# Four chained attention blocks on eight cores: the second block's norms applied to its products, its input transposed unscaled, and new orders on every engine

## Chip, cores and metric

One Trainium2 chip, all 8 NeuronCores. The same program runs on each core, for two of the sixteen sequences, with no traffic between cores. The metric is the device time of the slowest core in microseconds, lower is better.

## The reference, cut to what is computed

Per sequence: x is 256 x 256 (T x D), the context ctx is 120 x 256, 16 heads, all float32.

```
def rmsnorm(x, g): return x * rsqrt(mean(x * x, -1) + EPS) * g
# block 0: cross attention, 16 heads of 16
x = rmsnorm(x + attention(rmsnorm(x, g_q) @ Wq, rmsnorm(ctx, g_c) @ Wk, rmsnorm(ctx, g_c) @ Wv) @ Wo, g_out)
# block 1: each token looks at 3 context rows around its index
q = rmsnorm(x, gamma_q) @ Wq.T;  k, v = rmsnorm(ctx, gamma_kv) @ Wk.T, rmsnorm(ctx, gamma_kv) @ Wv.T
w = square(relu(q k / sqrt(hd))) where |key - index| <= 1;  x = x + (w / sum(w)) v @ Wo.T
# block 2: causal self attention (S), cross attention (C), feed-forward (F), each followed by a layer norm
x = ln(x + self_attention(x)) * g1 + b1;  y = ln(x + cross_attention(x, ctx)) * g2 + b2
x = ln(y + relu(y @ w1 + b1f) @ w2 + b2f) * g3 + b3
# block 3: cross attention with 16 heads of 64, then a layer norm without gains
out = ln(attention3(x, ctx, ctx) @ W_O + x)
```

## The kernel before

A core keeps everything in SBUF and works on its two sequences as slots 0 and 1, called a and b below. The work is cut into steps, written name.block.index (OUT.0.0 is the output product of block 0, xT.S.0 the transposition ahead of self attention). `ORDER` holds, for each slot, the list of its steps. `TURNS` holds, for each engine, how many steps it takes from slot a, then from slot b, and so on in turn: the two tables together fix the order of the instructions of each engine, by hand as it were, and each engine runs them strictly in that order. Semaphores between engines carry the data dependences. A step that an engine has no part in costs it nothing.

TensorE (PE) writes two banks of PSUM for each slot that ScalarE (ACT) empties (PA) and two that VectorE (DVE) empties (PD); `BANKS` says how many of each a step uses. GpSimd (POOL) adds epsilon and raises to -1/2 for each norm (L505 and L509; L529 to L541 for block 1), makes half of the masked keys KM (L563), normalises block 3's probabilities (L571) and applies the layer norms' gains and shifts to the residual X (step "residual", L554 and L557). SyncE (SP) issues the DMAs: at the start ctx, x, masks, indices and weights, and then the trips through a scratch in HBM that reorder the heads of Q, K and V ("sout" writes, L433, "sin" reads, L446; "qout"/"qin" for cross attention; "cout"/"cin" for the context), and the reload of weights ("load").

The places that the change and the prediction speak of:

- Context. cnorm squares CX (L597), cscale multiplies it by two roots, one for each epsilon, into CN (L602, L603), cT turns CX and both scaled copies (six transpositions, L980 and L984, two banks) and evicts them with gains into CT (L609 to L615). k, v and kv1 are the products that read CT.
- The start of scores. DVE's list begins with masks (L787, L789), hot (the one-hot indices, L794, which wait for the DMA of idx), and km (L802). S.0.0 on PE (L1107) needs Q, the masks and KM.
- Block 0's end and block 1. OUT.0.0 is added to X by DVE (L883); ACT squares X and X * g_out (L735); outnorm and xnorm on POOL make the roots; xscale (L743) writes the scaled X1, xT.1.0 (L1000) turns it, q1 multiplies, ACT evicts Q1 (L670). outscale (L898) makes X itself. GK, W, GV and GA are the three-key attention on DVE (L830 to L852).
- Layer norms. ln: statistics on DVE (L907, L909); POOL's sum and power; scale: (X - mean) * root on DVE in one instruction for each half (L922; L917 in block 3); xT on PE (L1000) waits for it. residual on POOL reads XN after that.

```
if st.name == "scale":
    dve.wait_ge(rstd_ready[s], 2 + LN_NO[blk] + i)
    for t in range(2):
        ins = dve.scalar_tensor_tensor(out=XN[s][:, t, :], in0=X[s][:, t, :], scalar=MV[s][:, t, 0:1],
                  in1=RSTD[s][:, t:t + 1].to_broadcast([P, D]), op0=ALU.subtract, op1=ALU.mult)
```

## Time and profile before

| what | value |
|---|---|
| timed runs | 291.81 and 292.19 us, median 292.0 |
| the profiled execution's own time | 294.99 us |
| its span on the slowest core (core 4) | 293.3 us, so 1.7 us lie around the span |
| spans of the eight cores | 285.5 to 293.3 us |
| PE busy on core 4 | 259.1 us, 88% of the span, 1632 matmul instructions |
| DVE, ACT, POOL busy on core 4 | 170.0, 146.5, 57.6 us |

How to read it: PE's share says that it is busy for most of the span, not that it could not be faster elsewhere; what an edit is worth is read from the places where PE waits, and for whom. The cores do the same work; they differ by when the first transfers land and by stretches with a lower granted clock.

### The profile page before, as it was taken

The page shows a single profiled execution, that of the slowest core. Times are in us where ns is not written, and L with a number is a line of the kernel's source. Part 1 is how long each engine was busy: PE and PEld are TensorE (multiplying, and loading weights), DVE is VectorE, ACT ScalarE, POOL GpSimd, SP SyncE. Part 2 cuts the span into 40 slices and gives each one's busy share as a digit, 9 for nine tenths or more (in the row PEclk, how much of TensorE's full clock was granted, in tenths as well). Part 3 has the DMA queues.
Part 4 walks back from the last instruction along what each step waited for, and adds up shares of the span by engine and source line. Part 5 has one row for each costly group of instructions (what it writes and reads, how often), then busy time and mean ns, then how long its engine had stood idle before and what let it go on. Part 6 is the DMA issues. An engine that isn't in the chain of part 4 may idle for free.

```text
span 293.3 us, 4436 instructions; the slowest of 8 cores (285.5 to 293.3 us)
## 1 busy us (share of the span) xinstructions
PE 259.1 (88%) x1632; PEld 185.5 (63%) x1632; DVE 170.0 (58%) x339; ACT 146.5 (50%) x318; POOL 57.6 (20%) x94
## 2 busy tenths in 40 slices
PE   1789989898999999988758969799999999999993
PEld 1664556577664555656534456667898887878682
DVE  4068973489824589866465767702163626997114
ACT  3945976653233576886313667135024406577600
POOL 4222000120000032001340000430023420455603
PEclk9999999999999999999995989959999999999999
DMA  7799500000355586650040470000000000000002
GB/s 149 242 311 313 132 2 0 0 3 0 87 87 96 86 110 66 100 225 0 20 53 20 55 280 7 0 2 0 0 2 0 3 0 1 0 2 2 0 0 72
DMA packets 49967, 18.55 MB, mean 63 GB/s; under 512 B 44122, under 2 KB 48154, under 8 KB 48666
## 3 DMA queue, kind: packets, MB, share of 16 engines
q1 hardware_dynamic: 49226, 17.22, 24.9%
q10 hardware_dynamic: 720, 1.06, 1.5%
q8 instruction: 13, 0.21, 0.3%
q14 instruction: 8, 0.07, 0.1%
HBM read 15.16 MB, written 3.11 MB: 62 GB/s over the span
## 4 chain that ended last, share of the span: by engine, by line
PE 70%; DVE 12%; ACT 6%; DMA 5%; issue 3%; POOL 2%; SPq 0%; POOLq 0%; DVEq 0%; ACTq 0%
PE PA L962 20%; PE PD L962 16%; PE PA L1145 9%; PE PD L1134 4%; PE PD L1121 3%; DMA OT<-scratch 3%; PE PD L1107 3%; PE PA L1153 3%; PE PA L1000 2%; DVE XN L922 2%; PE PA L1175 2%; DVE NM L820 2%; DVE X L883 2%; DVE BN L907 2%; PE PD L1184 2%
## 5 line engine op out<-in xcount | busy, mean ns | idle before, releaser
L820 DVE TENSOR_REDUCE NM<-PD 128x4 f32<-128x480 f32 (+2 forms) x72 | 44.7, 663 | 28.6 <-PE PD L1134 9.7
L705 ACT ACTIVATE PB<-PB 128x480 f32<-128x480 f32 (+1 forms) x68 | 40.1, 612 | 6.5 <-DVE PB L824 6.5
L824 DVE TENSOR_TENSOR PB<-PD,NM 128x480 f32<-128x480 f32 (+1 forms) x68 | 42.1, 661 | 0.0
L1145 PE MATMUL PA<-ID,PB 128*120 128x128 f32 (+1 forms) x272 | 39.3, 284 | 1.6 <-ACT PB L705 1.1
L1145 PEld LDWEIGHTS PA<-ID,PB 128*120 128x120 f32 (+1 forms) x272 | 30.9, 142 | 14.1 <-issue 7.2
L962 PE MATMUL PA<-XT,W 128*128 128x256 f32 x144 | 36.0, 402 | 0.0
L722 ACT ACTIVATE PT<-PA 120x512 f32<-120x512 f32 (+1 forms) x56 | 31.7, 596 | 6.6 <-PE PA L1145 6.3
L962 PEld LDWEIGHTS PA<-XT,W 128*128 128x128 f32 x144 | 28.0, 202 | 5.7 <-issue 1.4
L962 PE MATMUL PD<-W,WIDE 128*128 128x256 f32 x128 | 28.7, 381 | 0.0
L962 PEld LDWEIGHTS PD<-W,WIDE 128*128 128x128 f32 x128 | 23.9, 190 | 4.0 <-issue 0.8
L505 POOL TENSOR_TENSOR VAR<-MV,EPS 128x2 f32<-128x2 f32 (+1 forms) x10 | 2.1, 209 | 107.5 <-DVE MV L909 107.5
L962 PE MATMUL PA<-W,XT 128*128 128x256 f32 (+1 forms) x64 | 21.0, 463 | 1.4 <-ACT XT L631 1.1
L698 ACT ACTIVATE WIDE<-PA 128x512 f32<-128x512 f32 x16 | 9.6, 598 | 18.1 <-PE PA L962 15.9
L563 POOL TENSOR_TENSOR KM<-KS,HM 128x480 f32<-128x480 f32 (+1 forms) x6 | 8.7, 1457 | 44.3 <-ACT KS L645 44.3
L962 PE MATMUL PA<-W,CT 128*120 128x256 f32 (+1 forms) x48 | 17.2, 487 | 0.0
L962 PEld LDWEIGHTS PA<-W,XT 128*128 128x128 f32 x64 | 11.9, 200 | 7.9 <-issue 3.9
L962 PE MATMUL PD<-W,XT 128*128 128x256 f32 x64 | 15.6, 386 | 1.0 <-ACT XT L654 0.7
L571 POOL TENSOR_TENSOR PB<-PB,REC 128x480 f32<-128x480 f32 x12 | 11.6, 986 | 22.9 <-DVE REC L862 22.9
L883 DVE TENSOR_TENSOR X<-PD,X 128x512 f32<-128x512 f32 x8 | 5.5, 692 | 18.1 <-PE PD L962 18.1
L631 ACT ACTIVATE XT<-PA,SHAPE 128x256 f32<-128x256 f32 x12 | 6.1, 560 | 17.8 <-PE PA L1000 17.7
L962 PEld LDWEIGHTS PD<-W,XT 128*128 128x128 f32 x64 | 11.7, 190 | 3.5 <-ACT XT L654 1.1
L1134 PE MATMUL PD<-KM,Q 64*128 64x512 f32 x48 | 13.5, 641 | 0.0
(161 smaller groups left out, 399.1 us busy)
## 6 DMA issues: line engine op xcount, KB each, us to landing
W<-wall SPq DMA_DIRECT2D x9, 1024.0 KB, 13.0
scratch<-WIDE SPq DMA_DIRECT2D x12, 128.0 KB, 2.2
W<-wall ACTq DMA_DIRECT2D x4, 256.0 KB, 8.3
ROW<-rows SPq DMA_DIRECT2D x1, 1024.0 KB, 17.1
...
```

What stands on the lines that cost most here:

```text
L571: gp.tensor_tensor(p, p, REC[s][:, i % RING, 0, 4 * e:4 * e + 4, None].to_broadcast([P, 4, C]), ALU.mult).then_inc(p_scaled[s], 1)
L698: act.activation(WIDE[s][:, i * 512:(i + 1) * 512], b, ACT.Copy, scale=0.125 if st.name == "q3" else 1.0).then_inc(a_empty[s], 1)
L705: act.activation(p, p, ACT.Exp).then_inc(exp_done[s], 1)
L722: act.activation(dst, b.rearrange("p (h n) -> p h n", h=4), ACT.Copy).then_inc(a_empty[s], 1)
L820: done = own_later(dve.tensor_reduce(NM[s][:, (2 * i + e) % RING, 0:nh], tiles[e], AX.X, ALU.max, negate=True))
L824: dve.tensor_tensor(probs(s, blk, 2 * i + e)[:, 0:nh * n].rearrange("p (h n) -> p h n", h=nh), tiles[e], NM[s][:, (2 * i + e) % RING, 0:nh ...
L883: dve.tensor_tensor(X[s][:, :, :], b, X[s][:, :, :], ALU.add).then_inc(d_empty[s], 1)
L962: ins = pe.matmul(out, lhs[k], rhs[k], start=(k == 0), stop=(k == len(lhs) - 1))
L1107: pe.matmul(tiles[e][:, 0:4 * C], Q[s][rows[e], p, qt * P:(qt + 1) * P], KM[s][rows[e], p, 0:4 * C], start=True, stop=False)
L1121: ins = pe.matmul(tiles[e][:, j * C:(j + 1) * C], WIDE[s][rows[e], m * T + qt * P:m * T + (qt + 1) * P], KT[s][rows[e], p, j, :], start=Tr ...
L1134: pe.matmul(tiles[e].rearrange("p (h n) -> p h n", h=nh), Q[s][rows[e], p, qt * P:(qt + 1) * P], keys_of, start=False, stop=True, skip_gro ...
L1145: ins = pe.transpose(b[0:n, j * P:(j + 1) * P], probs(s, blk, i)[:, j * n:(j + 1) * n], ID[:, :])
```

## The change

- Context: one scaled copy instead of two. cT turns CX and one scaled copy (four transpositions, one bank), the first two without waiting for the norm. kv1 multiplies the unscaled context, and ACT applies the root when it evicts KV1 and KVH.
- Block 1: the step xscale.1.0 is gone. xT.1.0 turns X as it stands after OUT.0.0; the gain at its eviction is GATE = g_out * gamma_q, made once on POOL in the step shift (which now also waits for SHAPE); Q1's eviction applies the root, in two instructions instead of one. outscale waits until xT.1.0 has read X.
- Layer norms: ln ends with a subtraction of the mean into XN on DVE (128x512), and scale multiplies XN by the root in one instruction (128x512), where there were two of 128x256 that did both.
- `ORDER` and `TURNS` are new for all engines. The one-hot products GK and GV stay as they are.

```
@@ BANKS, ORDER, TURNS
-    "masks": (0, 0), "cnorm": (0, 0), "cscale": (0, 0), "cT": (2, 0), "v": (1, 0), "k": (1, 0),
+    "masks": (0, 0), "cnorm": (0, 0), "cscale": (0, 0), "cT": (1, 0), "v": (1, 0), "k": (1, 0),
...
-        0, 60, 84, 8, 9, 17, 7, 33, 12, 6, 25, 33, 94, 77,
+        73, 58, 3, 9, 1, 3, 13, 48, 47, 60, 93, 55,
...
@@ gpsimd, step shift
+                    gp.wait_ge(shape_in, 32)
+                    gp.wait_ge(cols_in, 16)
+                    gp.tensor_tensor(GATE[:, :], SHAPE[:, :, ROWS.index("g_out")], COLS[:, 4:6], ALU.mult).then_inc(gate_ready, 1)
                     gp.wait_ge(rows_in, 16)
@@ scalar
-                    act.activation(CN[s][:, 0, :], CX[s][:, :], ACT.Copy, scale=CRSTD[s][0:C, 0:1])
-                    act.activation(CN[s][:, 1, :], CX[s][:, :], ACT.Copy, scale=CRSTD[s][0:C, 1:2])\
+                    act.activation(CN[s][:, 0, :], CX[s][:, :], ACT.Copy, scale=CRSTD[s][0:C, 0:1])\
                        .then_inc(cn_ready[s], 1)
...
                     for k in range(2):
                         ins = act.activation(CT[s][:, 2 + k, :], b[:, 2 + k, 0:C], ACT.Copy, scale=COLS[:, 2 + k:3 + k])
-                    ins.then_inc(a_empty[s], 1)
-                    b = bank(s, a + 1).rearrange("p (j n) -> p j n", n=P)
+                    ins.then_inc(context_turned[s], 1)
+                    act.activation(CT[s][:, 0:2, :], b[:, 0:2, 0:C], ACT.Copy)
...
+                        if blk == "1":
+                            act.wait_ge(gate_ready, 1)
+                        gains = COLS if blk == "0" else GATE
...
-                    act.activation(KV1[s], b, ACT.Copy)
-                    act.activation(KVH[s][:, :], b, ACT.Copy).then_inc(a_empty[s], 1)
+                    act.activation(KV1[s], b, ACT.Copy, scale=CRSTD[s][0:C, 1:2])
+                    act.activation(KVH[s][:, :], b, ACT.Copy, scale=CRSTD[s][0:C, 1:2]).then_inc(a_empty[s], 1)
                 if st.name == "q1":
                     b = bank(s, a).rearrange("p (t c) -> p t c", t=2)
-                    act.activation(Q1[s][:, :, :], b, ACT.Copy).then_inc(a_empty[s], 1)
+                    act.wait_ge(rstd_ready[s], 2)
+                    for t in range(2):
+                        ins = act.activation(Q1[s][:, t, :], b[:, t, :], ACT.Copy, scale=RSTD[s][:, 2 + t:3 + t])
+                    ins.then_inc(a_empty[s], 1)
@@ vector
                     dve.wait_ge(rstd_ready[s], 2)
+                    dve.wait_ge(a_full[s], BANK_NO["xT", "1", 0, s][0] + 1)
...
                     ins.then_inc(moments[s], 1)
+                    dve.wait_ge(moments[s], LN_NO[blk] + i)
+                    part = slice(i, i + 1) if blk == "3" else slice(0, 2)
+                    n = part.stop - part.start
+                    centred[s, i] = own_later(dve.tensor_tensor(
+                        XN[s][:, part, :], X[s][:, part, :], MV[s][:, part, 0:1].to_broadcast([P, n, D]), ALU.subtract))
                 if st.name == "scale":
...
-                        for t in range(2):
-                            ins = dve.scalar_tensor_tensor(out=XN[s][:, t, :], in0=X[s][:, t, :], scalar=MV[s][:, t, 0:1],
-                                                           in1=RSTD[s][:, t:t + 1].to_broadcast([P, D]),
-                                                           op0=ALU.subtract, op1=ALU.mult)
-                        ins.then_inc(x_ready[s], 1)
+                    dve.wait_ge(dve_done, centred[s, i])
+                    part = slice(i, i + 1) if blk == "3" else slice(0, 2)
+                    n = part.stop - part.start
+                    dve.tensor_tensor(XN[s][:, part, :], XN[s][:, part, :], RSTD[s][:, part, None].to_broadcast([P, n, D]),
+                                      ALU.mult).then_inc(x_ready[s], 1)
@@ tensor
-                    pe.wait_ge(cn_ready[s], 1)
+                    pe.wait_ge(ctx_loaded[s], 16)
                     b = bank_a(s, a)
                     for j in range(4):
+                        if j == 2:
+                            pe.wait_ge(cn_ready[s], 1)
...
-                    b = bank_a(s, a + 1)
-                    for j in range(2):
-                        ins = pe.transpose(b[:, j * P:j * P + C], CN[s][:, 1, j * P:(j + 1) * P], ID[0:C, 0:C])
-                    ins.then_inc(a_full[s], 1)
...
+                    elif blk == "1":
+                        src = X[s]
+                        after_d(s, by_d("OUT", "0", 0, s))
```

What the tables move is seen in the instructions of an engine in a row. VectorE at the start, before; HOT0 and KM0 belong to slot a, HOT1 and KM1 to slot b, and the first NM reads the scores of slot a:

```order
11 L787 TENSOR_SCALAR BIAS0<-MROW0 1x120 x2
12 L789 CAST MASK0<-MCOL0 120x1
13 L787 TENSOR_SCALAR BIAS1<-MROW1 1x120 x2
14 L789 CAST MASK1<-MCOL1 120x1
15 L794 TENSOR_SCALAR HOT0<-WIDE0,KEY 120x256 x3
16 L802 TENSOR_TENSOR KM0<-KS0,HM4 128x480
17 L802 TENSOR_TENSOR KM1<-KS1,HM4 128x480
18 L820 TENSOR_REDUCE NM0<-PD0 128x4 x2
```

and now:

```order
11 L796 TENSOR_SCALAR BIAS1<-MROW1 1x120 x2
12 L798 CAST MASK1<-MCOL1 120x1
13 L796 TENSOR_SCALAR BIAS0<-MROW0 1x120 x2
14 L798 CAST MASK0<-MCOL0 120x1
15 L803 TENSOR_SCALAR HOT0<-WIDE0,KEY 120x256 x3
16 L811 TENSOR_TENSOR KM1<-KS1,HM4 128x480
17 L803 TENSOR_SCALAR HOT1<-WIDE1,KEY 120x256 x3
18 L811 TENSOR_TENSOR KM0<-KS0,HM4 128x480
19 L829 TENSOR_REDUCE NM0<-PD0 128x4 x2
```

KM of slot a, which the first scores need, now stands behind KM of slot b and the three one-hot instructions of slot b; the wait for the DMA of idx (ahead of HOT) stays ahead of both.

GpSimd from the layer norm of self attention, slot a, to that of cross attention, slot a, before (VAR and RSTD are a norm's two instructions, X<-XN,ROW and X<-X,ROW a residual, KM the keys of cross attention):

```order
L505 TENSOR_TENSOR VAR<-MV,EPS 128x2
L509 TENSOR_TENSOR RSTD<-VAR,NHALF 128x2
L554 TENSOR_TENSOR X<-XN,ROW 128x512
L557 TENSOR_TENSOR X<-X,ROW 128x512
L505 TENSOR_TENSOR VAR<-MV,EPS 128x2
L509 TENSOR_TENSOR RSTD<-VAR,NHALF 128x2
L563 TENSOR_TENSOR KM<-KS,HM 128x480 x2
L505 TENSOR_TENSOR VAR<-MV,EPS 128x2
L509 TENSOR_TENSOR RSTD<-VAR,NHALF 128x2
L554 TENSOR_TENSOR X<-XN,ROW 128x512
L557 TENSOR_TENSOR X<-X,ROW 128x512
```

and now:

```order
L508 TENSOR_TENSOR VAR<-MV,EPS 128x2
L512 TENSOR_TENSOR RSTD<-VAR,NHALF 128x2
L508 TENSOR_TENSOR VAR<-MV,EPS 128x2
L512 TENSOR_TENSOR RSTD<-VAR,NHALF 128x2
L569 TENSOR_TENSOR KM<-KS,HM 128x480
L560 TENSOR_TENSOR X<-XN,ROW 128x512
L563 TENSOR_TENSOR X<-X,ROW 128x512
L569 TENSOR_TENSOR KM<-KS,HM 128x480
L560 TENSOR_TENSOR X<-XN,ROW 128x512
L563 TENSOR_TENSOR X<-X,ROW 128x512
L508 TENSOR_TENSOR VAR<-MV,EPS 128x2
L512 TENSOR_TENSOR RSTD<-VAR,NHALF 128x2
```

Both residuals of self attention now run ahead of the norm of cross attention; in before one of them (slot b's) followed it at once. Behind the second norm stands one KM instead of two.

SyncE where self attention begins, before (scratch<-CN is cout, scratch<-WIDE sout, OT and XN<-scratch sin):

```order
L408 DMA scratch<-CN 120x256 x4
L433 DMA scratch<-WIDE 128x256 x2
L446 DMA OT<-scratch 128x8x16 x2
L446 DMA XN<-scratch 128x8x16 x2
L433 DMA scratch<-WIDE 128x256 x2
L446 DMA OT<-scratch 128x8x16 x2
```

and now:

```order
L411 DMA scratch<-CN 120x256 x2
L436 DMA scratch<-WIDE 128x256 x4
L449 DMA OT<-scratch 128x8x16 x2
L449 DMA XN<-scratch 128x8x16 x2
L411 DMA scratch<-CN 120x256 x2
L449 DMA OT<-scratch 128x8x16 x2
```

The first reads of Q and K (slot a) are now issued behind the second pair of writes, so behind the wait for the eviction of qkv.S.1; and on TensorE the step v3.3.0 of slot a, which stood between qkv.S.1 and those keys' transposition, now stands ahead of qkv.S.0.

## Rows read from the trace of the kernel before

**Rows 1.** Cores: span and mean granted clock

```profile
core 2: 290.4 us, clock 0.980
...
core 4: 293.3 us, clock 0.970
```

**Rows 2.** Waits of TensorE on core 2: total, times, longest

```profile
PE PA L1000 <- DVE XN L922: 6.9, 4, 2.7
```

**Rows 3.** Timeline of VectorE, core 2, at the start: start, length, then what

```profile
19.46 0.88 DVE L794 TENSOR_SCALAR HOT<-WIDE,KEY 120x256 fp32r<-120x256 int32 x3 [3.86 <-DMA WIDE<-idx]
20.26 1.22 DVE L802 TENSOR_TENSOR KM<-KS,HM 128x480 f32<-128x480 f32 x2
```

**Rows 4.** Timeline of TensorE, core 2: the first scores

```profile
21.01 1.07 PE L1107 MATMUL PD<-KM,Q 64*128 64x480 f32 x4 [2.94 <-issue]
```

**Rows 5.** Windows, core 2, block 1: length, then PE, PEld, DVE, ACT, POOL busy

```profile
49.00:78.00 29.00, 26.44 (x148) 20.13 (x148) 19.93 (x37) 13.32 (x40) 3.19 (x8) 1.00 0.00 1
```

**Rows 6.** Timeline of SyncE's queue, core 4, at the start

```profile
15.47 15.77 SPq L399 DMA_DIRECT2D SHAPE<-rows  x2
```

**Rows 7.** Timeline of SyncE's queue, core 2, where self attention begins

```profile
84.30 2.13 SPq L446 DMA_DIRECT2D XN<-scratch  x2
86.48 1.15 SPq L433 DMA_DIRECT2D scratch<-WIDE  x2
```

**Rows 8.** Transfers into XN, self attention, core 4

```profile
DMA to landing us min/median/max: 2.9/3.0/3.2
```

**Rows 9.** Timeline of ScalarE, core 2: evictions of qkv.S.1, v3.3.0 and the keys

```profile
83.07 0.60 ACT L682 ACTIVATE WIDE<-PA 128x512 f32<-128x512 f32 x1 [2.07 <-PE PA L962]
84.85 0.60 ACT L675 ACTIVATE CN<-PA 120x512 f32<-120x512 f32 x1 [1.18 <-PE PA L962]
...
91.37 0.39 ACT L645 ACTIVATE KS<-PA 128x256 f32<-128x256 f32 x1
```

**Rows 10.** Timeline, core 2: norm of self attention, slot a

```profile
140.56 0.88 DVE L922 SCALAR_TENSOR_TENSOR XN<-X,MV,RSTD 128x256 f32<-128x256 f32 x2 [1.08 <-POOL RSTD L509]
```

**Rows 11.** Timeline, core 2: norm of self attention, slot b

```profile
152.93 2.33 DVE L922 SCALAR_TENSOR_TENSOR XN<-X,MV,RSTD 128x256 f32<-128x256 f32 x2 [1.09 <-POOL RSTD L509]
...
152.87 2.11 POOL L563 TENSOR_TENSOR KM<-KS,HM 128x480 f32<-128x480 f32 x2
...
155.32 0.66 PE L1000 MATMUL PA<-ID,XN 128*128 128x128 f32 x4 [2.72 <-DVE XN L922]
```

**Rows 12.** Timeline, core 2: norm of cross attention, slot a

```profile
186.59 2.88 DVE L922 SCALAR_TENSOR_TENSOR XN<-X,MV,RSTD 128x256 f32<-128x256 f32 x2 [1.08 <-POOL RSTD L509]
...
186.52 1.26 POOL L554 TENSOR_TENSOR X<-XN,ROW 128x512 f32<-128x512 f32 x1
...
189.52 0.66 PE L1000 MATMUL PA<-ID,XN 128*128 128x128 f32 x4 [2.46 <-DVE XN L922]
```

**Rows 13.** Windows of core 2 (first two) and core 0: clock is the third number from the end

```profile
147.00:165.00 18.00, 12.97 (x53) 7.79 (x50) 9.30 (x16) 5.91 (x14) 2.98 (x4) 0.81 0.29 44
185.00:200.00 15.00, 12.54 (x79) 9.96 (x78) 5.33 (x10) 5.16 (x12) 5.98 (x6) 0.89 0.00 1
...
185.00:200.00 15.00, 12.39 (x88) 9.51 (x88) 4.71 (x7) 7.03 (x15) 4.92 (x4) 1.00 0.01 1
```

**Rows 14.** Timeline, core 2: norms of block 3, slots a and b

```profile
283.94 0.19 POOL L505 TENSOR_TENSOR VAR<-MV,EPS 128x1 f32<-128x1 f32 x1 [10.67 <-DVE MV L909]
...
286.57 0.46 DVE L917 SCALAR_TENSOR_TENSOR XN<-X,MV,RSTD 128x256 f32<-128x256 f32 x1
286.73 0.35 POOL L505 TENSOR_TENSOR VAR<-MV,EPS 128x1 f32<-128x1 f32 x1 [1.05 <-DVE MV L909]
```

**Rows 15.** VectorE groups by form: an instruction like the two new ones

```profile
L898 DVE TENSOR_TENSOR X<-XN,RSTD 128x512 f32<-128x512 f32 x2 | 1.4, 682 | 0.0
```

**Rows 16.** Timeline of TensorE, core 2: norm of the feed-forward, slot b

```profile
240.26 0.66 PE L1000 MATMUL PA<-ID,XN 128*128 128x128 f32 x4 [0.25 <-DVE XN L922]
```

**Rows 17.** Chain that ended last, core 4: start, length, what

```profile
164.50 8.22 DMA OT<-scratch
```

More of the change, by code:

```diff
@@ L250, in build @@
         CN = two("CN", [C, 2, D])
+        GATE = sb("GATE", [P, 2])
         CT = two("CT", [P, 6, C])
@@ L315, in build @@
         cn_ready = sem2("cn_ready")
+        context_turned = sem2("context_turned")
+        gate_ready = sem("gate_ready")
         xn_ready = sem2("xn_ready")
@@ L622, in _ @@
                     if blk in "01":
-                        c = 0 if blk == "0" else 4
+                        if blk == "1":
+                            act.wait_ge(gate_ready, 1)
+                        gains = COLS if blk == "0" else GATE
                         for k in range(2):
-                            ins = act.activation(XT[s][:, k, :], b[:, k, :], ACT.Copy, scale=COLS[:, c + k:c + k + 1])
+                            ins = act.activation(XT[s][:, k, :], b[:, k, :], ACT.Copy, scale=gains[:, k:k + 1])
                         ins.then_inc(a_empty[s], 1)
@@ L738, in _ @@
                 if st.name == "xscale":
[L740 to L741 removed]
+                    act.wait_ge(rstd_ready[s], 1)
                     for t in range(2):
[L743 removed]
+                        ins = act.activation(XN[s][:, t, :], X[s][:, t, :], ACT.Copy, scale=RSTD[s][:, t:t + 1])
                     ins.then_inc(xn_ready[s], 1)
```

24 lines of the change are left out of this document (8 added, 16 removed), and 94 rows, old and new, of tables (ORDER, TURNS).

## The prediction

> **What bounds the kernel now.** I read the cores first: spans from 285.5 to 293.3 us. The profiled execution took 294.99 us with core 4 at 293.3, so 1.7 us lie around the span. Core 4 was hit by something the others were not: a read of Q in cross attention took 8.22 us to land [rows 17]. The next slowest is core 2 with 290.4 [rows 1], and 290.4 + 1.7 = 292.1 agrees with the median of the timed runs, 292.0. So I make the sum on core 2 and take the slowest core of an ordinary run to look like it.
>
> TensorE is busy for nearly all of the span, and its work hardly changes (four transpositions of 120x120 less). So the change can only give what PE spends in waits, or at a lower clock. The waits of PE name DVE's layer-norm scale with 6.9 us in four places [rows 2]. Two of these are long, and in both GpSimd is at work on SBUF at the same time: two instructions of DVE took 2.33 us beside POOL's two KM and 2.88 us beside POOL's residual, where the same two take 0.88 us alone [rows 10 to 12]. After both, the windows show PE at a lower mean clock, 0.81 and 0.89; core 0, which waited the same 2.46 us at the second place, kept 1.00 [rows 13]. The rest is the start, where the first scores begin only at 21.01 [rows 4], and block 1, where PE was busy 26.44 of 29 us [rows 5].
>
> **The start.** The context's edits save a copy on ACT and two transpositions for each slot ahead of k, and k can start earlier. That gains nothing: the first scores waited for KM of slot a, and that for the one-hot instructions, which waited for idx to land at 19.46 [rows 3]. In the new list KM of slot a stands behind three more one-hot instructions (0.88 us) and the other KM (half of 1.22). So 0.88 + 0.61 = 1.5 us later: +1.5. The product q of slot b stands behind these scores on PE as before, so everything moves along. Bounds: 0, where Q and not KM comes last, and 2.2, where the masks of slot b land late and DVE's mask instructions of slot a (now behind them) count too. On a slow core idx is late, so I take 1.5.
>
> **Block 1.** The path OUT, squares, POOL, xscale (0.9 us), transposition, q1 loses xscale and the norm: the transposition needs only X. GATE is made long before: the issue of SHAPE ends at 31.2 [rows 6] and block 1 starts at about 50. Q1's second eviction instruction and POOL's two roots lie beside PE's products of slot b. What the shorter path can give is PE's idle time in the stretch, 29 - 26.44 = 2.56 us [rows 5]. The second half of the stretch is paced by DVE's three-key attention (19.93 us of 29 busy), from which nothing is taken. Bounds 0 and -2.56; I take half, -1.3. The waits added to outscale (xT.1.0 has read X) are met early and cost nothing.
>
> **Keys of self attention.** Before, the step v3.3.0 stood between qkv.S.1 and the transposition of the keys; its eviction is 1.78 us behind that of qkv.S.1, and the keys' eviction 8.30 us behind it [rows 9]. Now v3.3.0 is ahead, so PE reaches the keys 8.30 - 1.78 = 6.5 us after the eviction of qkv.S.1 begins, its transposition some 0.5 earlier: 6.0. The reads, however, are now issued behind the second pair of writes: 0.60 (eviction) + 1.15 (two writes) + 1.0 (two reads of Q) + about half of 2.13 until the last read of K is issued + 3.0 to land [rows 7 to 9] = 6.9. A new wait of 0.9: +0.9. Bounds 0, and 6.1 if such a read takes the 8.22 us of rows 17.
>
> **Layer norms.** Each now has a subtraction of 128x512 and a multiplication of 128x512, 0.68 us each by the nearest row [rows 15], instead of 0.88 for two instructions. If the subtraction lay wholly beside POOL's sum and power, the path would lose 0.88 - 0.68 = 0.2. But the subtraction is issued in the same moment as POOL's sum (both wait for the same statistics), and it reads SBUF twice. The trace has one such meeting: in block 3 POOL's sum took 0.35 instead of 0.19 and ended with the DVE instruction that had begun before it [rows 14]. So I expect the root about 0.55 later, and 0.55 - 0.2 = +0.35 for a norm that PE waits for. Bounds -0.2 and +0.5. By place:
> - Self attention, slot a: +0.35.
> - Self attention, slot b: behind the root POOL now has one KM (1.05) instead of two. Before, XN was ready 2.33 after the start of scale. Now it would be 0.55 later, then 1.05 + some 0.45 of its own: 2.05 instead of 2.33: -0.3 (bounds -1.2, +0.5). PE still waits about 2.4, so I leave the clock as it was.
> - Cross attention, slot a: no residual follows the root any more; both were moved ahead of it. Scale takes 0.68 instead of 2.88, the root is 0.55 later: 1.65 sooner, and PE has the transpositions T.C.4 of slot b to do in the rest. Of the wait of 2.46 [rows 12] I expect 0.15 to be left: -2.3. The lower clock behind it, 0.11 of 15 us = 1.65 on core 2 [rows 13], goes with the wait: -1.5. Late next is XT's eviction by ACT, which slot b's work covers.
> - Cross attention b and feed-forward b: PE waited 0 and 0.25 [rows 16]; each is 0.35 later and the slack is small: +0.6 together (bounds 0, +1.0).
> - Block 3, last norm: one more DVE instruction of half size (0.34) and POOL's sum held up: +0.2 (bounds -0.1, +0.35).
>
> The residuals of feed-forward now stand behind all of POOL's normalising and still end before the first output product is added; nothing is charged. The rest of the new order, self and cross attention above all, I cannot price from rows; it is 0, with half of the 2.56 us of rows 5 either way as bound.
>
> Sum: 1.5 - 1.3 + 0.9 + 0.35 - 0.3 - 2.3 - 1.5 + 0.6 + 0.2 = -1.85. On core 2: 290.4 - 1.85 = 288.55, and with 1.7 around it 290.2 us. That is 0.6% under the median of the runs.
>
> What the Trainium skill says of this stands apart from the sum. Its page "SBUF — State Buffer", section "Who interferes with whom", has VectorE and GpSimd share one pair of ports, held for a whole instruction by whichever starts first, and names a VectorE instruction with two SBUF inputs as one that contends with a GpSimd instruction reading SBUF. The trace agrees in both directions (2.88 instead of 0.88 us on DVE, 0.35 instead of 0.19 on POOL). It speaks against the new subtraction, which has two such inputs, where a reader of the diff would count it as hidden. Held for the full 0.68, the root would come 0.65 later rather than 0.55, and the sum would be some 0.4 higher.
>
> **Rivals.**
> - A. The subtraction does lie beside POOL (POOL's small instructions slip in first). For: most POOL sums in the trace take 0.19. Against: rows 14. Five places at 0.55 less: 290.2 - 2.7 = 287.5 us.
> - B. The wait at self attention b gets short enough that the clock stays up. Its mean of 0.81 over 18 us, of which PE was busy 12.97, is worth 0.19 x 12.97 = 2.4 us [rows 13]. For: after 2.46 us of waiting at cross attention core 0 kept its clock. Against: I expect some 2.4 us of waiting still, and the slowest of eight cores would have to keep it. 290.2 - 2.4 = 287.8 us.
> - C. The new order fits much better where I could price nothing, and fills block 1 wholly: -1.3 and another -1.3, with A or B in part: 286 us. For: all five engines' tables were made anew. Against: PE's waits outside the named places are small.
> - D. Slower than before, through the reads of K in self attention: they stand behind the second writes, so PE has no slack there. Before, PE came 1.8 us later and a slow transfer was covered. If the last read lands in 8.22 us, as one did on core 4, PE stands 6.1 instead of 0.9 us: 290.2 + 5.2 = 295.4 us. It decides from 3.0 + 1.8 = 4.8 us to landing on (290.2 + 1.8 = 292.0). Against: all eight such transfers on core 4 took 2.9 to 3.2 us [rows 8].
> - E. The change does not shorten anything at cross attention (something else follows the root there, or PE waits for ACT): 290.2 + 3.8 = 294.0 us.
>
> **Chances.** Forecast 0.49, A 0.13, B 0.12, C 0.14, D 0.07, E 0.05. The predicted time is the forecast's, 290.2 us. The range reaches down to C and up past the bounds of the start and of the keys' wait: 286.2 to 293.2. A change of 2% is 5.8 us, about what a measurement of this kernel can tell from no change. Faster by more (under 286.2): most of C and the cases in which A and B meet, 0.17. Slower by more (over 297.8): only D at its worst, 0.03. Within: 0.80.
>
> **What would show each step.** Start: first scores at about 22.5 on the core with the latest idx, with HOT of slot b ahead of KM. Block 1: over 27 of 29 us busy. Keys: a wait of PE for XN<-scratch, about 1 us, that was not there. Norms: POOL's sum behind the subtraction at 0.6 or more instead of 0.19, the multiplication at 0.68; at cross attention no wait over 0.5 and a clock of 1.00 on every core; at self attention b still over 2 us of waiting and a clock well under 1. The prediction is wrong if POOL's sums stay at 0.19 (A), if the clock holds at self attention b (B), or if PE's waits in self attention change by more than a microsecond.

## The result, and the profile after

The changed kernel ran in 293.93 us (median of 43 runs, 291.41 to 301.24) against 292.27 us of the kernel before in the same comparison (42 runs): ratio 1.0040, 95% interval 1.0021 to 1.0058. It is slower by 0.4%, under the 2% that count as a difference. The prediction was 290.2 us, 0.6% faster, with a range of 286.2 to 293.2: the time lies above the range and moved to the other side. Two repeats beside other kernels gave 0.9988 (0.9943 to 1.0034) and 1.0078 (1.0034 to 1.0122).

The slowest core does not tell the whole story. In some executions some of the cores run slower as a whole, whatever the kernel, so from here on all medians of times and of cores are those of the fast runs alone. The median core took 288.6 us before (69 runs of eight cores, beside the experiments) and 287.3, 287.0 and 287.9 us after (38, 9 and 8 runs): some 1.2 us less. But nine cores in ten stay under 290.8 us before and under 291.6 us after (in the same comparison 290.6 and 290.9, in another 290.2 and 291.8): the common core is faster, and the late ones are somewhat later. The profiled execution, cores:

```profile
core 1: 287.3 us, clock 0.982
core 2: 290.0 us, clock 0.971
core 3: 296.1 us, clock 0.968
...
core 6: 284.8 us, clock 0.983
```

This execution took 297.78 us, led by core 3, where TensorE waited 3.87 us for a transfer in cross attention; the readings below are from cores 1, 2 and 4. To compare stages I take the start of the VectorE instruction that adds an output product to X, once for each slot and attention block, on each core. Its rows on core 1 (before, the same three stood at 86.92, 136.81 and 149.18):

```profile
86.96 0.69 DVE L892 TENSOR_TENSOR X<-PD,X 128x512 f32<-128x512 f32 x1 [4.19 <-PE PD L971]
...
137.58 0.69 DVE L892 TENSOR_TENSOR X<-PD,X 128x512 f32<-128x512 f32 x1 [0.68 <-PE PD L971]
...
150.26 0.69 DVE L892 TENSOR_TENSOR X<-PD,X 128x512 f32<-128x512 f32 x1 [3.43 <-PE PD L971]
```

The means of the stages between these marks, over the eight cores of the profile before and the 24 cores of the three profiles after (the changed kernel was profiled three times). "Least" is the shortest on any core; I read it as a core on which no late transfer and no lower clock fell into the stage, and call that core undisturbed:

| stage | mean before | mean after | difference | predicted | least before | least after |
|---|---|---|---|---|---|---|
| first scores begin | 19.17 | 20.29 | +1.12 | +1.5 | 18.12 | 18.62 |
| to OUT.0.0 a | 29.90 | 31.19 | +1.29 | 0 | 29.89 | 30.12 |
| to OUT.1.0 b (block 1) | 37.78 | 34.79 | -2.99 | -1.3 | 37.75 | 34.77 |
| to OUT.S.0 a (self attention) | 49.18 | 51.68 | +2.50 | +0.9 | 48.90 | 50.61 |
| to OUT.S.0 b (norm S a) | 12.37 | 13.13 | +0.76 | +0.35 | 12.36 | 12.68 |
| to OUT.C.0 a (norm S b) | 33.58 | 34.19 | +0.61 | -0.3 | 32.76 | 33.13 |
| to OUT.C.0 b (norm C a) | 29.68 | 26.26 | -3.42 | -3.8 | 28.80 | 26.25 |
| to the end | 76.59 | 77.03 | +0.44 | +0.8 | 76.55 | 76.94 |

The first scores, core 2. VectorE and then TensorE (before: [rows 3, 4]):

```profile
17.79 0.88 DVE L803 TENSOR_SCALAR HOT<-WIDE,KEY 120x256 fp32r<-120x256 int32 x3 [1.96 <-DMA WIDE<-idx]
18.59 0.65 DVE L811 TENSOR_TENSOR KM<-KS,HM 128x480 f32<-128x480 f32 x1
19.16 0.87 DVE L803 TENSOR_SCALAR HOT<-WIDE,KEY 120x256 fp32r<-120x256 int32 x3
19.94 0.65 DVE L811 TENSOR_TENSOR KM<-KS,HM 128x480 f32<-128x480 f32 x1
...
20.69 1.92 PE L1118 MATMUL PD<-KM,Q 64*128 64x480 f32 x4 [3.25 <-issue]
...
22.95 2.59 PE L971 MATMUL PA<-XT,W 128*128 128x256 f32 x8
```

Here idx, the DMA of the indices, was early (17.79, where it was 19.46 before), and still the scores begin at 20.69, behind HOT and KM of the other slot. After the wait of 3.25 us TensorE ran at the lower of its two levels (1.2 GHz): four scores took 1.92 us instead of 1.07, and q of slot b 2.59 instead of 1.99. The stage to OUT.0.0 a took 31.57 to 33.01 us on 15 of the 24 cores, those where such a loss follows this wait (of 2.0 to 4.1 us), and 30.1 us on the other nine.

Windows of core 2: block 1, norm S b, norm C a; the clock is the third number from the end (before: [rows 5, 13]):

```profile
49.00:78.00 29.00, 28.28 (x161) 21.83 (x162) 20.55 (x40) 14.31 (x42) 3.19 (x8) 1.00 0.04 10
147.00:165.00 18.00, 12.64 (x65) 7.51 (x58) 7.75 (x16) 4.88 (x11) 8.32 (x8) 0.90 0.22 37
185.00:200.00 15.00, 14.66 (x96) 13.34 (x94) 5.76 (x14) 7.37 (x16) 3.95 (x4) 1.00 0.00 1
```

A fixed window holds other work in the two kernels. Between the two marks of block 1 (core 3 before, core 6 after), TensorE was idle for 2.84 and 1.17 us, and busy for 34.93 and 33.61:

```profile
48.25:86.02 37.77, 34.93 (x177) 24.56 (x176) 24.90 (x47) 16.50 (x45) 3.19 (x8) 1.00 0.16 35
...
48.75:83.53 34.78, 33.61 (x173) 24.17 (x173) 24.10 (x44) 15.52 (x43) 3.19 (x8) 1.00 0.13 28
```

Self attention, core 1: ScalarE, then TensorE. OT is the eviction of the first product of probabilities and values, slot a; PB are exponentials. Before, TensorE waited 0.51 us at this place, for VectorE (the first line):

```profile
117.20 0.63 PE L1184 MATMUL PD<-ID,OT 128*128 128x128 f32 x4 [0.51 <-DVE PB L824]
...
116.31 1.15 ACT L714 ACTIVATE PB<-PB 128x512 f32<-128x512 f32 x2 [1.69 <-DVE PB L833]
117.37 0.58 ACT L717 ACTIVATE OT<-PA 128x512 f32<-128x512 f32 x1
...
111.04 1.53 PE L1156 MATMUL PA<-ID,PB 128*128 128x128 f32 x12
...
118.00 0.66 PE L1195 MATMUL PD<-ID,OT 128*128 128x128 f32 x4 [1.87 <-ACT OT L717]
```

and the same place on core 4, TensorE:

```profile
115.14 0.66 PE L1195 MATMUL PD<-ID,OT 128*128 128x128 f32 x4 [1.87 <-ACT OT L717]
...
117.35 2.81 PE L1156 MATMUL PA<-ID,PB 128*128 128x128 f32 x12
```

Twelve transpositions took 2.81 us on core 4, behind the same wait, where they take 1.53 at the full clock. The instructions behind this wait lost 1.4 to 1.6 us so on 11 of the 24 cores.

Norm S a, core 2 (before: [rows 10], where POOL's sum took 0.19 us, and the first line here, of core 1 before), then norm S b ([rows 11]):

```profile
140.73 0.66 PE L1000 MATMUL PA<-ID,XN 128*128 128x128 f32 x4 [1.46 <-DVE XN L922]
...
141.26 0.69 DVE L924 TENSOR_TENSOR XN<-X,MV 128x512 f32<-128x512 f32 x1
142.81 0.69 DVE L933 TENSOR_TENSOR XN<-XN,RSTD 128x512 f32<-128x512 f32 x1 [0.86 <-POOL RSTD L512]
...
141.31 0.70 POOL L508 TENSOR_TENSOR VAR<-MV,EPS 128x2 f32<-128x2 f32 x1 [24.32 <-DVE MV L919]
...
143.56 1.06 PE L1010 MATMUL PA<-ID,XN 128*128 128x128 f32 x4 [1.77 <-DVE XN L933]
...
157.09 1.47 DVE L933 TENSOR_TENSOR XN<-XN,RSTD 128x512 f32<-128x512 f32 x1 [0.86 <-POOL RSTD L512]
...
158.61 0.66 PE L1010 MATMUL PA<-ID,XN 128*128 128x128 f32 x4 [1.18 <-DVE XN L933]
```

POOL's sum of 128x2 now takes 0.70 us: it is held for as long as the subtraction runs. Norm C a, core 2 ([rows 12]), and the transposition of the keys and the norm of the feed-forward, slot b ([rows 16]):

```profile
190.22 0.69 DVE L933 TENSOR_TENSOR XN<-XN,RSTD 128x512 f32<-128x512 f32 x1 [0.87 <-POOL RSTD L512]
...
190.99 1.27 POOL L560 TENSOR_TENSOR X<-XN,ROW 128x512 f32<-128x512 f32 x1 [0.80 <-DVE XN L933]
...
190.97 0.66 PE L1010 MATMUL PA<-ID,XN 128*128 128x128 f32 x4 [0.34 <-DVE XN L933]
...
89.83 0.44 PE L1084 MATMUL PA<-ID,XN 128*128 128x128 f32 x2 [0.46 <-DMA XN<-scratch]
...
240.01 0.66 PE L1010 MATMUL PA<-ID,XN 128*128 128x128 f32 x4 [0.56 <-DVE XN L933]
```

### The profile page after: what moved, and what is told of

The parts are those of the page before. It is cut to its first block, busy times and chain, and to the rows that moved or that the text cites. A ratio compares the mean times of both kernels' runs of the same rounds, so it can differ in the third digit from the quotient of the medians.

```text
span 296.1 us, 4436 instructions; the slowest of 8 cores (284.8 to 296.1 us)
## 1 busy us (share of the span) xinstructions
PE 257.1 (87%) x1628; PEld 181.8 (61%) x1628; DVE 170.7 (58%) x343; ACT 143.8 (49%) x314; POOL 60.6 (20%) x95
## 4 chain that ended last, share of the span: by engine, by line
PE 62%; DVE 13%; DMA 9%; ACT 5%; SPq 3%; POOL 3%; issue 2%; POOLq 0%; DVEq 0%; ACTq 0%
PE PA L971 16%; PE PD L971 15%; PE PA L1156 8%; DMA MCOL<-mask 3%; PE PD L1145 3%; PE PD L1118 3%; PE PD L1132 3%; DMA OT<-scratch 3%; PE PA L1164 3%; PE PA L1186 2%; DVE NM L829 2%; PE PD L1195 2%; DMA XN<-scratch 2%; DVE BN L917 2%; DVE XN L933 2%
## 5 line engine op out<-in xcount | busy, mean ns | idle before, releaser
L714 ACT ACTIVATE PB<-PB 128x480 f32<-128x480 f32 (+1 forms) x68 | 39.4, 616 | 12.3 <-DVE PB L833 12.3
L1156 PEld LDWEIGHTS PA<-ID,PB 128*120 128x120 f32 (+1 forms) x272 | 30.3, 141 | 17.8 <-issue 11.1
L1156 PE MATMUL PA<-ID,PB 128*120 128x128 f32 (+1 forms) x272 | 38.7, 282 | 2.3 <-ACT PB L714 1.3
L971 PE MATMUL PA<-XT,W 128*128 128x256 f32 x144 | 34.2, 389 | 0.3 <-issue 0.3
L971 PEld LDWEIGHTS PA<-XT,W 128*128 128x128 f32 x144 | 26.9, 193 | 5.7 <-issue 1.6
L508 POOL TENSOR_TENSOR VAR<-MV,EPS 128x2 f32<-128x2 f32 (+1 forms) x10 | 5.9, 591 | 102.1 <-DVE MV L919 102.1
L569 POOL TENSOR_TENSOR KM<-KS,HM 128x480 f32<-128x480 f32 (+1 forms) x6 | 7.8, 1297 | 52.0 <-ACT KS L651 48.7
L1145 PE MATMUL PD<-KM,Q 64*128 64x512 f32 x48 | 14.5, 682 | 0.0
L877 DVE TENSOR_SCALAR SUM<-PD 128x16 f32<-128x16 f32 x12 | 2.1, 173 | 20.9 <-PE PD L1195 20.9
```

Source lines behind the costliest of these rows:

```text
L714: act.activation(p, p, ACT.Exp).then_inc(exp_done[s], 1)
L971: ins = pe.matmul(out, lhs[k], rhs[k], start=(k == 0), stop=(k == len(lhs) - 1))
L1145: pe.matmul(tiles[e].rearrange("p (h n) -> p h n", h=nh), Q[s][rows[e], p, qt * P:(qt + 1) * P], keys_of, start=False, stop=True, skip_gro ...
L1156: ins = pe.transpose(b[0:n, j * P:(j + 1) * P], probs(s, blk, i)[:, j * n:(j + 1) * n], ID[:, :])
```

## The experiments

Each ratio is to the kernel before on the same chip. "Median core" is the median over all cores, as above; before it is 288.6 us. e1 to e4 share one chip, c1 and e5 to e7 a second, e8 to e11 a third, e12, e13 and c2 a fourth; the changed kernel's own ratio differs by 0.009 between c1 and c2, so small differences of ratios across chips say nothing.

| kernel | ratio | 95% interval | median core, us |
|---|---|---|---|
| e1 OT first | 0.9895 | 0.9852 to 0.9939 | 285.85 |
| e2 old norm | 0.9899 | 0.9858 to 0.9939 | 286.05 |
| e3 before, residual first | 0.9868 | 0.9801 to 0.9934 | 285.3 |
| e4 all edits, old orders | 1.0256 | 1.0206 to 1.0305 | 297.1 |
| c1 changed kernel | 0.9988 | 0.9943 to 1.0034 | 287.0 |
| e5 e4, shift later | 1.0034 | 0.9990 to 1.0079 | 289.1 |
| e6 old orders combined | 0.9899 | 0.9851 to 0.9946 | 285.1 |
| e7 start | 0.9929 | 0.9878 to 0.9980 | 285.4 |
| e8 e1, e2 and e7 | 0.9871 | 0.9828 to 0.9914 | 282.3 |
| e9 e8, xscale back | 1.0281 | 1.0234 to 1.0328 | 294.5 |
| e10 e8, reads first | 0.9822 | 0.9750 to 0.9893 | 282.55 |
| e11 e1 and e7 | 0.9872 | 0.9826 to 0.9917 | 284.6 |
| e12 e8, keys before indices | 0.9786 | 0.9725 to 0.9847 | 281.15 |
| e13 changed, keys before indices | 0.9932 | 0.9888 to 0.9975 | 285.35 |
| c2 changed kernel | 1.0078 | 1.0034 to 1.0122 | 287.9 |

Theory T1 puts the loss into the order of self attention, T2 into the norms' new form, T3 into the start. The context's edits are in every kernel but before and e3, and no run takes them out alone.

**e1, the eviction of OT first.**

```diff
@@ ORDER, slot a
-M.S.4 E.S.8 PV.S.0 OTT.S.0
+M.S.4 PV.S.0 E.S.8 OTT.S.0
@@ the list that TURNS makes for ScalarE (a, b: the slots)
-kpT.S.1b E.S.8a E.S.2b PV.S.0a E.S.3b
+kpT.S.1b PV.S.0a E.S.8a E.S.2b E.S.3b
```

> The changed kernel with one step moved on ScalarE: in self attention, slot a, the eviction of the first probabilities-times-values product (OT) stands ahead of two exponential steps (one of slot a, one of slot b), where it stood in the kernel before; it was behind them in the changed kernel. Theory T1 (the loss sits in self attention's order): TensorE's wait of 1.87 us for this eviction falls to about 0.5 us, the transpositions and scores behind it keep the full clock on every core, and the time falls by 1.3 us (cores that kept the clock) to 2.9 us (cores that lost it): ratio to the kernel before 0.994 to 0.9995 instead of 1.004. Rival T2 (the new form of the norm is the cause): the wait shrinks, but VectorE, which paces the stretch, gives it back before the output product; ratio 1.002 to 1.005. Rival T3 (what is lost is lost at the start): the same as T2 here.

ScalarE and TensorE on core 1:

```profile
113.24 0.60 ACT L718 ACTIVATE OT<-PA 128x512 f32<-128x512 f32 x1 [1.00 <-PE PA L1184]
113.93 1.67 ACT L715 ACTIVATE PB<-PB 128x512 f32<-128x512 f32 x3
...
114.04 0.63 PE L1196 MATMUL PD<-ID,OT 128*128 128x128 f32 x4 [0.29 <-DVE PB L834]
```

The wait fell from 1.87 to 0.29 us, the shortest self attention from 50.61 to 49.01 us (before: 48.90) and the mean from 51.68 to 49.81. So 1.60 us of the stage's undisturbed loss of 1.71 was this one step, and nothing took it back. No core lost clock at this place any more (11 of 24 had). The median core is 1.15 us under that of c1. The ratio fell more than T1 had said (0.9895, under 0.994); part of it can be the difference between chips.

**e2, the norms as before** (the change's edits to ln and scale taken back).

```diff
@@ vector, step ln
-                    dve.wait_ge(moments[s], LN_NO[blk] + i)
...
-                    centred[s, i] = own_later(dve.tensor_tensor(
-                        XN[s][:, part, :], X[s][:, part, :], MV[s][:, part, 0:1].to_broadcast([P, n, D]), ALU.subtract))
@@ vector, step scale
-                    dve.wait_ge(dve_done, centred[s, i])
...
+                    dve.wait_ge(moments[s], LN_NO[blk] + i)
...
+                            ins = dve.scalar_tensor_tensor(out=XN[s][:, t, :], in0=X[s][:, t, :], scalar=MV[s][:, t, 0:1],
```

> The changed kernel with the layer norms as they were before: subtraction and multiplication in one VectorE instruction per half, nothing beside POOL's sum. T2: POOL's sum takes 0.19 us again instead of 0.59, TensorE's wait at the norm of self attention a falls from 1.77 to 1.46 us, the clock does not fall behind it on any core, and the time falls by 0.3 us at each of three places and by 1.5 more where the clock fell: ratio 0.996 to 1.000. T1: only the 0.3 us at one or two places: ratio 1.001 to 1.004. In both the subtraction's price of 0.35 us for a norm that is waited for is tested: 1.46 against 1.77 us at self attention a.

Norm S a on core 1, POOL, VectorE, TensorE; the last line but one is TensorE 6.4 us later, the last the same place on core 1 of before:

```profile
136.16 0.20 POOL L508 TENSOR_TENSOR VAR<-MV,EPS 128x2 f32<-128x2 f32 x1 [22.95 <-DVE MV L918]
...
137.17 0.88 DVE L931 SCALAR_TENSOR_TENSOR XN<-X,MV,RSTD 128x256 f32<-128x256 f32 x2 [1.08 <-POOL RSTD L512]
...
138.10 0.65 PE L1010 MATMUL PA<-ID,XN 128*128 128x128 f32 x4 [1.46 <-DVE XN L931]
...
144.52 3.08 PE L971 MATMUL PD<-W,XT 128*128 128x256 f32 x8 [0.69 <-ACT XT L660]
...
147.15 1.99 PE L962 MATMUL PD<-W,XT 128*128 128x256 f32 x8 [0.48 <-ACT XT L654]
```

0.20 and 1.46 instead of 0.70 and 1.77: the price of the new form at a norm that is waited for is 0.31 us, where 0.35 was predicted. In the stages: 0.31 at norm S a (12.68 to 12.37), 0.31 at norm C a (26.26 to 25.95), 0.71 behind it (77.03 to 76.32). The ratio, 0.9899, lies below what either theory had said. T2's other half needs the rows. Four of eight cores still took 1.0 to 1.5 us longer in this stage (12.96 in the mean, up to 13.88), but not behind the norm: there the transpositions kept the full clock on every core (0.65 above). The lower clock began two waits later, at the eight products behind a wait of 0.69 us for XT (3.08 instead of 1.99). In the old orders that wait is 0.48 us, with two transpositions of the context just ahead of it.

So the stage has two places where the clock falls, and the profiles of all kernels tell them apart. Directly behind the norm's wait it fell on 18 of 72 cores with the new form (1.77 us) and on none of 64 with the old (1.46 us), in either order. Behind the third wait it fell on 16 of the 84 cores with the new orders that still had the full clock (0.69 us), and on none of 34 with the old orders (0.48 us).

**e3, the kernel before with one step of POOL moved.**

```diff
@@ the list that TURNS makes for GpSimd
-km.C.1a ln.C.0a residual.S.0b residual.C.0a
+km.C.1a residual.S.0b ln.C.0a residual.C.0a
```

> The kernel before with one step moved on GpSimd: the residual of self attention, slot b, ahead of the sum and power of the norm of cross attention, slot a, instead of behind them; all else of before. The prediction's term (cross attention a: -2.3 of waiting and -1.5 of clock): the two VectorE instructions take 0.88 instead of 2.88 us, TensorE's wait of 2.46 us falls under 0.5, and the time falls by 2.3 to 3.8 us: ratio 0.987 to 0.992. Rival (given back later, because TensorE then meets VectorE or ScalarE earlier in slot b's part): the wait goes, but the output product of cross attention b begins less than 1 us earlier: ratio 0.997 to 1.000.

Norm C a on core 2, VectorE, then TensorE:

```profile
184.70 0.88 DVE L922 SCALAR_TENSOR_TENSOR XN<-X,MV,RSTD 128x256 f32<-128x256 f32 x2 [1.09 <-POOL RSTD L509]
...
185.63 0.66 PE L1000 MATMUL PA<-ID,XN 128*128 128x128 f32 x4 [0.47 <-DVE XN L922]
```

0.88 instead of 2.88 us, the wait 0.47 instead of 2.46, the stage 26.82 us on every core, where it had been 28.80 on four cores and 30.1 to 31.7 on the four that had lost clock. The term was right and is kept to the end; this move alone, without any edit of arithmetic, takes 3.3 us off the median core, and its ratio, 0.9868, is no higher than that of e8 (0.9871), which puts three other parts together.

**e4 and e5, all edits in the old orders.** e4 takes the orders of before; e5 also moves shift.

```diff
@@ e5, the list for GpSimd
-km.0.1a shift.C.0a km.0.0b km.0.1b outnorm.0.0a
+km.0.1a km.0.0b km.0.1b shift.C.0a outnorm.0.0a
```

> All edits of the change (context, block 1, norms) with the orders of the kernel before (without the step xscale, which is gone, and with one bank less for cT). If the orders are what costs (T1, T3): no wait of 1.87 us, the start as before, block 1 some 1.3 us shorter, the norms 0.3 us longer at two or three places, cross attention a still waited for: ratio 0.994 to 0.999, so below the changed kernel by 0.5 to 1%. If the edits themselves cost (T2): ratio 1.002 to 1.006.

> The kernel of e4 (all edits, orders of before) with the step shift, which now holds the wait for SHAPE, behind the keys of slot b on GpSimd instead of ahead of them. e4's 6.3 us wait of TensorE for these keys (GpSimd stood 20 us at GATE) goes. T1 (orders cost): no wait of 1.87 us in self attention, block 1 shorter by about 1.3, ratio 0.992 to 0.999, lower than the changed kernel. T2 (the edits cost): ratio 1.002 or more.

In e4, core 2, GpSimd stood 20 us at the new instruction, ahead of slot b's keys, and TensorE waited for these:

```profile
36.92 0.19 POOL L520 TENSOR_TENSOR GATE<-SHAPE,COLS 128x2 f32<-128x2 f32 x1 [20.22 <-DMA SHAPE<-rows]
...
38.79 1.97 PE L1118 MATMUL PD<-KM,Q 64*128 64x480 f32 x4 [6.27 <-POOL KM L569]
```

Its ratio of 1.0256 is outside both forecasts, by this one wait. Mended in e5, the edits in the old orders are no gain: 1.0034, median core 289.1. From OUT.0.0 a to OUT.1.0 b they took 38.2 us in the mean and 37.7 at least (before: 37.8 and 37.75), so block 1's edit gives nothing there; the norms took 12.68 to 14.28, and behind C b 77.32. T1's forecast for e5 was wrong: the edits do not pay in the old orders.

**e6, e5 with the old norms and the residual first** (the edits of e2 and e3).

> Orders of before, with the context's and block 1's edits, the layer norms as before, the step shift behind slot b's keys, and the residual of self attention b ahead of the norm of cross attention a. Should add block 1's gain (1.3 us, up to 2.6) to e3's (some 3.4 us of the typical core): ratio 0.980 to 0.985; if block 1's shorter path is covered by VectorE's three-key attention, the same as e3, 0.987.

Median core 285.1, e3's within 0.2: the second branch, as e5 says (the ratio, 0.9899, has the forecast 0.987 in its interval).

**e7, VectorE's start as before.**

```diff
@@ the list for VectorE
-masks.0.0b masks.0.0a hot.0.0a km.0.0b hot.0.0b km.0.0a M.0.0a M.0.0b
+masks.0.0b masks.0.0a hot.0.0a km.0.0a km.0.0b M.0.0a hot.0.0b M.0.0b
```

> The changed kernel with VectorE's first steps as before: the keys KM of slot a right behind the one-hot indices of slot a, those of slot b and its one-hot indices after them. The prediction's term (+1.5 at the start): the first scores begin 1.3 to 1.5 us earlier and all that follows with them: ratio 0.4 to 0.5% below that of the changed kernel in this call. Rival: something else (block 0's evictions, the order behind the first scores) paces block 0 of slot a, and the output product OUT.0.0 of slot b begins at the same time: no change of the total.

The first scores began at 19.05 us in the mean instead of 20.29, and all eight cores took 30.1 us to OUT.0.0 a, where 15 of 24 had taken 31.6 to 33.0 in the changed kernel (e8 to e11 have the same start: 5 of their 32 cores still lost clock). The median core is 1.6 us under c1's. So the start's loss had two parts: KM late, and the clock behind a longer wait.

**e8 to e11, the parts together.** e8 has the edits of e1, e2 and e7. e9 is e8 with the step xscale again (ScalarE's list: outnorm a, xnorm a, xscale a, xT a; xscale b behind ckv.C.0a), e10 is e8 with SyncE's reads of Q and K first, e11 has only e1's and e7's edits.

```diff
@@ e9, scalar, step xscale
+                    src, dst, c = (X[s], XN[s], 0) if blk == "0" else (XN[s], X1[s], 2)
@@ e9, tensor, step xT
+                        src = XN[s] if blk == "0" else X1[s]
@@ e10, the list for SyncE
-cout.C.0a sout.S.0a sout.S.1a sin.S.0a cout.C.0b sin.S.1a
+cout.C.0a sout.S.0a sin.S.0a sout.S.1a cout.C.0b sin.S.1a
```

> The changed kernel with three things put back together: the OT eviction first (e1), the layer norms in one step (e2), VectorE's start (e7). If their effects are separate, the stages add up (typical core, us): start 19.1, block 0 a 30.1, b 8.0, block 1 26.8, self attention a 49.0 to 50.6, b 12.4, to cross attention a 33.1 to 33.4, b 25.9, the rest 76.3: a median core of 281 to 283 us instead of 288.8 of the kernel before, ratio 0.973 to 0.982. If the waits only move: the median core stays at 285 and the ratio at 0.987 to 0.99.

> e8 with block 1's edit undone: the step xscale is back on ScalarE (two instructions, 0.9 us a slot), xT.1.0 turns the scaled X1, Q1 is evicted in one instruction without the root, GATE is gone. Theory E (the edit makes the gain of block 1): from OUT.0.0 of slot a to OUT.1.0 of slot b 1.3 us or more longer than the 34.8 of e8. Theory O (the order makes it): 34.8 to 35.3, no other stage changes.

> e8 with SyncE's first reads of Q and K (slot a) issued ahead of the second pair of writes, as before. The prediction's term (+0.9 for the keys): TensorE's wait for XN<-scratch of 0.4 to 0.6 us at about 90 us goes, self attention a is 0.4 to 0.6 us shorter on the typical core and a slow transfer is covered; ratio up to 0.2% under e8's. Rival: the stretch is paced by VectorE's softmax steps, which take the time back: no difference.

> The changed kernel with its new norms and only the two order edits (OT eviction first, VectorE's start). Against e8 it gives the price of the norms' new form where nothing else is late: 0.32 at self attention b, 0.31 at cross attention b, 0.7 behind it, so 1.3 to 1.7 us (0.5% in the ratio) and more on cores whose clock falls behind the wait of 1.77 us. If POOL's held sum costs nothing: equal to e8.

e8: the stages add up, median core 282.3 as expected (281 to 283), but the ratio of 0.9871 is above its range (0.973 to 0.982), and the same as e11's and e3's within 0.0003: the slowest core does not follow in full. Core 7, VectorE and TensorE, shows one such core:

```profile
19.38 0.88 DVE L803 TENSOR_SCALAR HOT<-WIDE,KEY 120x256 fp32r<-120x256 int32 x3 [3.00 <-DMA WIDE<-idx]
...
20.92 1.97 PE L1119 MATMUL PD<-KM,Q 64*128 64x480 f32 x4 [4.14 <-issue]
```

e9, core 2, TensorE at the transposition xT.1.0 of slots a and b:

```profile
53.36 1.11 PE L1000 MATMUL PA<-ID,WIDE 128*128 128x128 f32 x4 [4.61 <-ACT WIDE L745]
68.52 1.12 PE L1000 MATMUL PA<-ID,WIDE 128*128 128x128 f32 x4 [3.38 <-ACT WIDE L745]
```

With the scaled X1 back, TensorE waits 4.6 and 3.4 us in the new order and loses its clock behind both: 46.55 us from OUT.0.0 a to OUT.1.0 b against 34.8, nine times the 1.3 that theory E had asked for. e9 keeps a list that was laid out for the short path, so it prices the pair, not the edit alone. With e5 it says that the gain in block 1 came neither by the edit in the old orders nor by this order without the edit; whether another order would give it without the edit was not tried.

e10: TensorE's wait for the first keys fell to 0 on seven of eight cores, and the median core, 282.55, is no lower: the rival's case, within the noise. It is not shown that the wait costs nothing: in e8 it was there on three cores only (0.76 to 1.03 us), and these took 49.5 to 50.7 us where the least is 49.0, while e10's own cores took up to 53.6 us, behind other transfers. e11 against e8: 2.3 us on the median core for the norms' form, of which 1.33 are the three stages above and some 0.3 the clock at norm S a (13.28 against 12.66 in the mean); the rest was not taken apart. The ratio does not show it (0.9872 and 0.9871).

**e12 and e13, the keys ahead of the indices**, and the changed kernel again.

```diff
@@ the list for VectorE, e12 (from e8)
-masks.0.0b masks.0.0a hot.0.0a km.0.0a km.0.0b M.0.0a hot.0.0b M.0.0b
+masks.0.0b masks.0.0a km.0.0a km.0.0b M.0.0a hot.0.0a M.0.0b hot.0.0b
```

> e8 with the masked keys KM of both slots ahead of the one-hot indices on VectorE, and the one-hot indices of slot a behind the first probabilities; the indices' DMA then holds nothing before the second probabilities. If the start and its spread over the cores come from idx (T3): the first scores begin at 17 to 18.5 us on every core instead of 17.3 to 21.8, TensorE's wait ahead of them is under 2 us, and no core runs the first scores at half the clock: S to OUT.0.0 a 30.1 on all cores instead of up to 32.9. Median core 1 to 1.5 us lower than e8's 282.3, the slowest core 3 us lower: ratio 0.972 to 0.980. Rival: masks or x land late on the same cores, the spread stays, and the gain is under 0.5 us.

> The changed kernel with the same single edit on VectorE. By T3 it takes the place of e7: start at 17 to 18.5 instead of 20.3, no half clock in block 0, ratio 0.985 to 0.992 beside the changed kernel's 0.999 to 1.004. Rival as for e12.

> The changed kernel itself once more, beside the others on one chip, for the spans of all cores in many runs. If the change makes the typical core faster and only the slowest core later, its median core lies 1 to 2 us under that of the kernel before and its ratio near 1.00; if it is slower everywhere, the median core is 1 us later too, and the ratio 1.004.

> The changed kernel itself, a second time beside others: a median core of 287.4 us as in c1, 1.4 under the kernel before (288.7), and a ratio of 0.997 to 1.004. Together with c1 and the comparison on record it says whether the slowest core is really later.

e12, core 7, VectorE and TensorE:

```profile
13.79 0.66 DVE L811 TENSOR_TENSOR KM<-KS,HM 128x480 f32<-128x480 f32 x1 [0.51 <-ACT KS L657]
...
21.91 0.87 DVE L803 TENSOR_SCALAR HOT<-WIDE,KEY 120x256 fp32r<-120x256 int32 x3
...
18.22 1.08 PE L1119 MATMUL PD<-KM,Q 64*128 64x480 f32 x4
```

The first scores began at 17.15 to 18.71 us on the eight cores (e8: 17.29 to 21.78), and all eight took 30.3 us to OUT.0.0 a (e8: 30.1 to 32.9). Ratio 0.9786: the fastest kernel of the study, 285.3 against 291.9 us in the median (of four and eleven runs), in an interval wholly under that of the changed kernel (it overlaps e8's and e10's). The median core is 1.15 us under e8's. In e13 seven of eight cores began by 18.75; on the eighth, at 20.40, something other than idx was late. e13 did not beat e7 (0.9932 and 0.9929; 0.985 to 0.992 was expected), so the gain of the keys' move over e7's start is not shown on the metric. c2's ratio, 1.0078, is above its forecast of 0.997 to 1.004.

## Why the prediction was wrong, point by point

The step that failed is the last of its working: "The rest of the new order, self and cross attention above all, I cannot price from rows; it is 0, with half of the 2.56 us of rows 5 either way as bound." It could have been priced. ScalarE's list puts two exponential steps, which wait for VectorE, ahead of an eviction that TensorE needs right after four transpositions, and the two lists show that without a trace. It measured 1.60 us on an undisturbed core and 1.87 in the mean (e1), outside the bound of 1.28. This is also what the prediction had named as a sign of being wrong: the wait there grew from 0.51 to 1.87 us. The second failure lies in the terms for the clock: the sum took the lower clock away at norm C a and put none in where new or longer waits arose, at the start (15 of 24 cores, 1.4 to 2.9 us each), in self attention (11 of 24, 1.4 to 1.6) and at norm S a (7 of 24, 1.4 to 1.6). The missing term alone would have moved 290.2 to about 292 us; it takes both failures to come near the 293.9 that was measured. The sum was also made on one core, and the metric takes the slowest of eight.

- Start, +1.5: measured +1.12; the mechanism was right (e7). That nothing else changes to OUT.0.0 a was wrong: +1.29, of which 0.23 is there on every core, and the rest is clock on 15 of 24 cores (e7, e12). Also, core 2 was no ordinary case: before, the first scores waited more than 1 us on two of eight cores only (2.94 and 1.98).
- Block 1, -1.3 with -2.56 as the end: measured -2.99 between the marks. Of this, 1.67 us is idle time of TensorE that went (2.84 to 1.17), within the bounds and near the term; the other 1.32 is busy time that the new order moved out of the stage (34.93 to 33.61), and it saves nothing where the work is only done elsewhere. Edit and order were needed together as far as was tried (e5, e9).
- Keys, +0.9 (its terms add to 6.8, so +0.8): the wait is there on six of the eight cores of the profile, 0.20 to 1.46 us, 0.46 on core 2. Taking it away gave nothing on the median core (e10).
- Norms' form, +0.35: 0.31 (e2). The mechanism and the size were right, for a core that keeps its clock; the clock directly behind the longer wait (5 of 24 cores) was not charged.
- Norm S b, -0.3: the transpositions began 5.01 us behind the mark instead of 5.38, 0.37 sooner, as foreseen; VectorE's instruction took 1.47. (The wait itself, 2.72 and 1.18 on core 2, is no measure: a late transfer stood ahead of it after, 1.01 us, and not before.) But the stage did not get shorter by it: 33.13 at least, where it was 32.76. With the old norms in the new orders (e2, e8) the transpositions began at 4.63 and the stage is 32.75, as before. So being sooner there was worth nothing, for a reason that was not taken apart, and the new form cost 0.38.
- Norm C a, -2.3 and -1.5: -3.42 in the mean, -2.86 of it by the residual's move alone (e3). The stage of before had lost 1.3 to 2.9 us of clock on four of eight cores and none on the others.
- Behind C b, +0.8: +0.44; the norms alone are 0.71, the new order gives some back.

Sum of the predicted terms -1.85; sum of the measured means +0.31; on undisturbed cores -2.51 in the stages, with +1.1 at the start, so -1.4, near what the median core shows (-0.7 to -1.6). The difference between mean and least, added over the stages, is 2.1 us before and 3.8 after: 0.0 to 1.1 to OUT.0.0 a, 0.3 to 1.1 in self attention, 0.0 to 0.5 at norm S a, 0.8 to 1.1 towards C a, and 0.9 to 0.0 at C a. With eight cores, the slowest is the one that met several of these, and the metric is that core; that this spread is the whole of its +0.4% is argued from the profiles, not shown by a run.

By the Trainium skill's page "SBUF — State Buffer", section "Who interferes with whom", the port pair is held for a whole instruction. The trace agrees: POOL's sum took 0.70 us beside a subtraction of 0.69, 0.20 without it. Its root then came 0.5 us later (0.55 in the sum, 0.65 in the estimate by the page), the multiplication saved 0.2, and 0.31 is left.

Open: why the clock falls behind a wait of 0.69, 1.77 or 1.87 us on some cores and not on others that run the same instructions. What the counts show is where it can fall: on 7 of 24 cores of the changed kernel in norm S a, five directly behind the norm's 1.77 us and two behind the 0.69 us for XT, and on none of 24 cores with old norms and old orders (before, e3, e6). A kernel that removes both waits was not made.
